# A mixture-of-experts layer on one core: the first slot's picks, the row numbers, expert 2's load and the shares are put elsewhere in the program

## The chip, the cores and the metric

The kernel runs on one core of a Trainium2 chip. The core has a matrix engine (TensorE, in the rows PE, with its weight loads as PEld), a vector engine (VectorE, DVE), an activation engine (ScalarE, ACT), a general engine (GpSimd, POOL) and SyncE (SP), which only issues DMA transfers here. Each runs its own program in order and waits on semaphores for the others. The metric is the device time of one execution in microseconds (us), lower is better.

## The reference

```python
x: [32, 32, 256]                       # 1024 tokens of 256 numbers
c = x @ W.T + scaling[adapter] * (x @ A[adapter].T) @ Bm[adapter].T    # conditioning: one of 8 adapters of rank 16 per batch row
logits = c @ w_gate.T                  # 8 experts
weights = softmax_integer(logits)      # fixed-point exp
top_w, top_i = top_k(weights, 2); top_w /= top_w.sum()
for e in range(8):                     # hidden size 704
    h = silu(c @ w1[e].T) * (c @ w3[e].T)
    out += combine[:, e:e+1] * (h @ w2[e].T)
return x + out
```

All in float32.

## The kernel before

**Precision.** Every large product is made of three passes: an operand is split into a high part (a rounded copy, made by ScalarE) and a low part (the value less its high part, made by VectorE or GpSimd), and TensorE adds high x low, high x high and low x high.

**Prologue.** TensorE makes the adapters' products, the logits and the conditioned rows `c` (`conditioned(b)`, four times two tiles of 128 tokens, in the banks `gu`). ScalarE copies them out (`c_copy`) and stores them to DRAM (`cond_rows`). From the logits VectorE makes the two chosen experts of each token (`picked`), and TensorE their ranks within an expert (`ranks`, 9 small products, L1095 to L1099, in the bank `xt`). VectorE then has two jobs, both in one program order: the polynomial of the integer softmax (L779 to L785), which is wanted only for the shares late in the kernel, and the positions (L789 to L808: `filled`, `based`, `base_of`, `pos`, `pos_i`). From the positions it makes one-hot arrays (`hot_s`, `hot_r`, `tok_s`, L811 to L816), from which TensorE makes the row numbers (`src`, L1113, 16 products, then `src_i` by VectorE, L832), and `picks` (L819), by which TensorE takes the rows of slot 0 straight out of `c_rows` (L1122) into `xt`.

**Slots.** The 2048 choices are sorted by expert into 23 slots of 128 rows. Slots 1 to 3 are gathered from `cond_rows` by their row numbers (`gather`, L457, three indirect DMAs of GpSimd, semaphores `rows_in`). Slots from 4 on are scattered by position to `slot_rows` in DRAM (`send`, L474, 16 indirect DMAs, two per token tile, `c_sent`) and loaded from there. `EARLY_TILES` says how many token tiles GpSimd sends ahead of the gathers. The gathers wait for `src_ready` and for the stores of `cond_rows`.

**Items.** Each slot has three items `i` (hidden columns 256, 256 and 192), 69 in all. In item i TensorE runs `gate_up(i)` (L1163 with the high rows, L1172 with the low ones), in every second of three items `turn_slot(s+1)` (L1143, transposes the next slot's rows, wants `rows_in`), `turn_hidden(i-1)` (L1179, wants VectorE's `hid`) and `down(i-2)` (L1202 to L1204, wants VectorE's `h_lo`). ScalarE runs `silu(i)` (L624), every third item `slot_hi` (L567), `hidden_hi(i-1)` (L567) and, in the first nine items, the high parts of experts 2 and 3 (`expert_hi`). VectorE runs `hidden(i)` (L878), every third item `slot_lo` (L870), `hidden_lo(i-1)` (L893) and `slot_out` (L899); between them it also makes the low parts of experts 0 and 1 (`expert_lo`, L861, and `expert_tail_lo`, L866) and `destinations()` (L841 to L853). The expert low parts that come ahead of item 0 on VectorE are those of expert 0 and the first of expert 1; `expert_lo(1, 1)` stands behind `hidden(0)`.

**Weights.** SyncE loads an expert's weights in three pieces (512, 896 and 640 KB) and two tails (64 KB each), `raw_weights(e)`, L372 and L374. Expert 1 lies in the tile `rows`, expert 3 in `raw_low`, the others in `raw`, where piece 0 waits for `raw_free[0]`, piece 1 for `raw_free[1]` and piece 2 for `w_ready`. Expert 2's load stands behind waits for `xt_done` (slot 0's product) and `rows_in[1]` (the first gather). ScalarE's `expert_hi(3, 1)` in item 7 waits for all of `c_sent`, since its target overlays `c_rows`.

**End.** The last 3 slots are not scattered but joined by products with one-hot arrays (`join`, L1220); GpSimd fetches their shares (`share`) by indirect DMA. `weights_of_choices` makes the shares in parts behind late items. VectorE then adds `x` (L970) and SyncE stores.

Of the kernel before, what the change touches and what calls it, by code (L numbers as in the profile page):

```python
# [68 lines left out]
EARLY_TILES = 2  # L69
# [7 lines left out]
SHARES_AT = ITEMS - 19  # L77
SHARES_BEHIND = 15
# [22 lines left out]
def moe_kernel(nc, x_dram, pack_dram, idx_dram, w_dram, wtail_dram, comb_dram, out_dram):  # L101
# [4 lines left out]
    with ExitStack() as ctx:  # L106
# [245 lines left out]
        turned_logits = ht[0][:, 0:2 * TILES * EXPERTS]  # L352
        rank_cols = TILES * EXPERTS
# [5 lines left out]
        def _(sp):  # L359
# [200 lines left out]
        def _(act):  # L560
# [93 lines left out]
            for i in range(ITEMS + 1):  # L654
# [27 lines left out]
        def _(dve):  # L682
# [65 lines left out]
            def full(i):  # L748
                return rt[:, i, :]
# [39 lines left out]
            chain(nc.vector.tensor_scalar(filled[:, :], xt[:, rank_cols:rank_cols + EXPERTS], 1.0 / P,  # L789
# [7 lines left out]
            chain(nc.vector.tensor_tensor(by_tile(full(other)), by_tile(xt[:, 0:rank_cols]),  # L797
                                          base_of[:, :].unsqueeze(1).broadcast_to([P, TILES, EXPERTS]), ALU.add))

            beside(nc.vector.scalar_tensor_tensor(first_pos[:, :], by_tile(full(other))[:, :, 0], 1.0,  # L800
                                                  picked[:, 0:TILES, 0], ALU.add, ALU.mult))
# [29 lines left out]
            dve.wait_ge(src_done, 1)  # L831
            nc.vector.tensor_copy(src_i[:, :], ht[1][:, src_at:src_at + SLOTS + 1]).then_inc(src_ready, 1)  # L832
# [81 lines left out]

            def weights_of_choices(part):
                by_choice = weight[:, :].rearrange("p (k t) -> p k t", t=TILES)
                if part == 0:
                    chain(nc.vector.tensor_scalar(rs[:, total, :], rs[:, total, :], 1.0, None, ALU.max))
# [4 lines left out]
                if part == 1:  # L923
# [15 lines left out]
            slot_lo(0)  # L939
            expert_lo(0, 2)  # L940
            expert_tail_lo(0).then_inc(w_ready, 1)
            expert_lo(1, 0)
            for i in range(ITEMS + 2):
# [15 lines left out]
                if SHARES_AT <= i < SHARES_AT + 4:  # L959
                    weights_of_choices(i - SHARES_AT)  # L960
# [13 lines left out]
        def _(pe):  # L974
# [120 lines left out]
            nc.tensor.matmul(xt[:, 0:rank_cols], before[:, :], picked[:, 0:TILES, :].rearrange("p t e -> p (t e)"),  # L1095
# [222 lines left out]
```

## Time and profile before

| what | value |
|---|---|
| median of 3 runs | 209.16 us (209.13 to 210.77) |
| the profiled execution's own time | 210.03 us |
| its span | 207.9 us |
| TensorE busy | 196.5 us (95%), 1241 instructions |
| VectorE busy | 105.9 us (51%) |
| ScalarE busy | 82.9 us (40%) |
| GpSimd busy | 136.0 us (65%) |
| mean DMA rate | 179 GB/s |

The span runs from the first to the last instruction on the core; the rest of an execution's time lies around it. TensorE is busy nearly throughout, with its few gaps in the first 60 us; from there to 194 us it has none that the profile lists. Groups below are lines of a timeline: start, duration, engine, line, operation, tile written from tiles read, count, and in brackets the idle time before it and what ended it. The same group may hold several instructions, of which the duration is the sum.

### The profile page before, as it was taken

What the parts mean: (1) busy time and instruction counts of PE and PEld (TensorE: products, weight loads), DVE (VectorE), ACT (ScalarE), POOL (GpSimd) and SP (SyncE); (2) the same over time, 40 slices, a digit from 0 to 9 for tenths busy, and PEclk for the clock granted to TensorE, in tenths of its full rate; (3) what the DMA queues carried; (4) which work ended last, traced back from release to release, by engine and by line L of the source; (5) the groups of instructions that cost most, each with busy time, mean ns of one, the idle gap of its engine ahead of it and who ended that gap; (6) DMA issues with size and microseconds to landing.
All of it is one profiled execution on the core that took longest, in us unless ns stands there. A gap on an engine that the chain in (4) does not pass through costs nothing.

```text
span 207.9 us, 3939 instructions
## 1 busy us (share of the span) xinstructions
PE 196.5 (95%) x1241; PEld 173.2 (83%) x1241; DVE 105.9 (51%) x305; ACT 82.9 (40%) x225; POOL 136.0 (65%) x116
## 2 busy tenths in 40 slices
PE   7699998799979999999999999999999999999990
PEld 6488987588868998899889888998888988888880
DVE  0578899954244453345435443544365434456632
ACT  2566582349472333243333333333323432355400
POOL 8200075877999949999999999994144375394000
PEclk9799999999999999999999999999999999999997
DMA  5999991999389990364455436004111212056005
GB/s 134 408 358 341 328 353 55 311 388 408 123 272 334 353 334 23 116 205 151 129 166 189 129 113 215 28 25 172 58 50 50 66 41 76 28 180 223 3 0 203
DMA packets 23330, 37.12 MB, mean 179 GB/s; under 512 B 2096, under 2 KB 17712, under 8 KB 23184
## 3 DMA queue, kind: packets, MB, share of 16 engines
q1 hardware_dynamic: 19680, 30.15, 43.6%
q0 software_dynamic: 1968, 5.12, 7.1%
q10 hardware_dynamic: 1664, 1.61, 2.4%
q8 instruction: 12, 0.20, 0.4%
q14 instruction: 6, 0.05, 0.1%
HBM read 25.45 MB, written 11.41 MB: 177 GB/s over the span
## 4 chain that ended last, share of the span: by engine, by line
PE 77%; DVE 9%; DMA 4%; POOL 3%; ACT 3%; issue 2%; DVEq 0%; SPq 0%; POOLq 0%
PE gu L1163 25%; PE gu L1172 12%; PE ya L1202 7%; PE ht L1179 7%; PE ya L1203 6%; PE ya L1204 6%; DMA x<-x_t 3%; POOL slot_rows L474 3%; PE xt L1143 2%; PE gu L1220 2%; PE xt L1122 2%; DVE w_all L861 2%; DMA slot_rows<-c_rows,pos_i 1%; ACT w_all L567 1%; PE ya L1197 1%
## 5 line engine op out<-in xcount | busy, mean ns | idle before, releaser
L1163 PE MATMUL gu<-w_all,xs_hi 128*128 (+2 forms) x276 | 70.4, 376 | 0.5 <-issue 0.5
L878 DVE TENSOR_TENSOR hid<-gu,sg 128x256 f32<-128x256 f32 x46 | 19.5, 425 | 64.8 <-ACT sg L624 64.8
L1163 PEld LDWEIGHTS gu<-w_all,xs_hi 128*128 128x128 f32 x276 | 46.6, 188 | 4.7 <-issue 0.7
L463 POOL TENSOR_TENSOR w_all<-raw,w_all 128x1024 fp32r<-128x1024 f32 (+2 forms) x15 | 46.9, 3138 | 0.1
L624 ACT ACTIVATE sg<-gu 128x256 f32<-128x256 f32 x46 | 17.7, 385 | 72.9 <-PE gu L1172 72.9
L1172 PE MATMUL gu<-w_all,xs_lo 128*128 (+1 forms) x138 | 40.5, 374 | 0.0
L1202 PE MATMUL ya<-w_all,h_hi 128*128 (+1 forms) x115 | 38.3, 333 | 0.4 <-DVE h_lo L893 0.4
L493 POOL DMA_INDIRECT expert_rows<-rows,dst_i x20 | 19.8, 991 | 22.6 <-DVE hid L878 12.7
L474 POOL DMA_INDIRECT slot_rows<-c_rows,pos_i x16 | 17.3, 1084 | 23.7 <-DVE pos_i L808 19.1
L1203 PE MATMUL ya<-w_all,h_hi 128*128 (+1 forms) x115 | 32.7, 285 | 0.0
L1204 PE MATMUL ya<-w_all,h_lo 128*128 (+1 forms) x115 | 32.2, 280 | 0.0
L893 DVE TENSOR_TENSOR h_lo<-ht,h_hi 128x256 fp32r<-128x256 f32 x69 | 28.6, 415 | 1.0 <-ACT h_hi L567 1.0
L1172 PEld LDWEIGHTS gu<-w_all,xs_lo 128*128 128x128 f32 x138 | 25.6, 188 | 3.8
L1179 PE MATMUL ht<-ident,hid 128*128 128x128 f32 x138 | 26.4, 273 | 2.0 <-DVE hid L885 1.0
L567 ACT ACTIVATE h_hi<-ht 128x256 fp32r<-128x256 f32 x69 | 26.8, 388 | 2.2 <-PE ht L1179 2.2
L1179 PEld LDWEIGHTS ht<-ident,hid 128*128 128x128 f32 x138 | 18.5, 141 | 6.7 <-DVE hid L885 1.5
L1202 PEld LDWEIGHTS ya<-w_all,h_hi 128*128 128x128 f32 x115 | 21.6, 188 | 2.5 <-issue 1.3
L1203 PEld LDWEIGHTS ya<-w_all,h_hi 128*128 128x128 f32 x115 | 21.8, 190 | 0.2
L1204 PEld LDWEIGHTS ya<-w_all,h_lo 128*128 128x128 f32 x115 | 21.7, 189 | 0.0
L522 POOL CAST w_all<-raw 128x1024 fp32r<-128x1024 f32 (+2 forms) x12 | 16.7, 1399 | 3.0 <-DMA raw<-expert_weights 2.9
L883 DVE TENSOR_TENSOR hid<-gu,sg 128x128 f32<-128x128 f32 x23 | 6.7, 291 | 16.5 <-ACT sg L629 16.5
L628 ACT ACTIVATE sg<-gu 128x128 f32<-128x128 f32 x23 | 6.4, 277 | 21.7 <-PE gu L1172 21.7
(194 smaller groups left out, 279.1 us busy)
## 6 DMA issues: line engine op xcount, KB each, us to landing
raw<-expert_weights SPq DMA_DIRECT2D x6, 896.0 KB, 6.2
raw<-expert_weights SPq DMA_DIRECT2D x6, 640.0 KB, 5.7
raw<-expert_weights SPq DMA_DIRECT2D x6, 512.0 KB, 4.1
slot_rows<-zeros SPq DMA_DIRECT2D x1, 2432.0 KB, 16.0
expert_rows<-zeros SPq DMA_DIRECT2D x1, 2048.0 KB, 14.0
rows<-expert_rows SPq DMA_DIRECT2D x8, 256.0 KB, 4.7
rows<-slot_rows SPq DMA_DIRECT2D x1, 1152.0 KB, 8.6
cond_rows<-c_rows ACTq DMA_DIRECT2D x4, 256.0 KB, 4.9
```

The costliest lines, as they stand in the source:

```text
L463: return nc.gpsimd.tensor_tensor(lo_part(e, cols), from_raw(e)[:, cols], as_f32(hi_part(e, cols)), ALU.subtract)
L474: nc.gpsimd.indirect_dma_start(out=xs_dram[:, :], out_offset=bass.IndirectOffsetOnAxis(ap=pos_i[:, j:j + 1], axis=0), in_=c_rows[:, t, :], ...
L493: nc.gpsimd.indirect_dma_start(out=y_dram[:, :], out_offset=bass.IndirectOffsetOnAxis(ap=dst_i[:, s:s + 1], axis=0), in_=rows[:, s, :], in ...
L567: return nc.scalar.activation(out, in_, ACT.Copy)
L878: nc.vector.tensor_tensor(hid[i % HBUFS][:, :].rearrange("p (a b) -> p a b", b=P), bank[:, :].rearrange("p (a k b) -> p a k b", k=2, b=P)[ ...
L893: nc.vector.tensor_tensor(h_lo[i % HBUFS][:, :], ht[i % 2][:, 0:2 * P], as_f32(h_hi[i % HBUFS][:, :]), ALU.subtract).then_inc(h_lo_ready, 1)
L1163: nc.tensor.matmul(out, stay_hi[:, kc * P:(kc + 1) * P], moving(at, part + first + kc * P, n), start=kc == 0 and part == HI_COLS, stop=False)
L1172: last = nc.tensor.matmul(out, stay_lo[:, kc * P:(kc + 1) * P], moving(at, first + kc * P, n), start=False, stop=kc == KC - 1)
L1179: last = nc.tensor.transpose(ht[i % 2][:, q * P:(q + 1) * P], hid[i % HBUFS][:, q * P:(q + 1) * P], ident[:, :])
L1202: nc.tensor.matmul(out, stay_hi, w_l, start=j == q == 0, stop=False)
L1203: nc.tensor.matmul(out, stay_hi, w_h, start=False, stop=False)
L1204: last = nc.tensor.matmul(out, stay_lo, w_h, start=False, stop=False)
```

## The change

- The nine products of the ranks go to the bank `ht[0]` (name `ranks`) instead of `xt`.
- On VectorE the polynomial (8 steps and one sum) leaves its place ahead of the positions, and `first_pos` and `picks` are made first, straight from the ranks. (For expert 0 the base is zero, so the positions of slot 0 are the ranks.)
- On TensorE the product of slot 0 (L1122) no longer stands behind the row numbers. The row numbers (`tokens_of_rows`) follow `gate_up(0)`, and `where_rows_belong` moves from item 0 to item 1.
- On VectorE the copy of the row numbers, `src_i`, moves behind `slot_lo(0)`, and `destinations()` from item 0 to item 1.
- GpSimd sends four token tiles (8 indirect DMAs) instead of two (4) ahead of the gathers.
- SyncE's load of expert 2 no longer waits for `xt_done` and `rows_in[1]`.
- The shares are made in six parts from item 47 on instead of four from item 50, with the polynomial as the first three; GpSimd fetches them behind scatter 12 instead of 15.
- The joins take the high part first, and the last layer's first two high parts need not wait for `y_out`.

```diff
-EARLY_TILES = 2
+EARLY_TILES = 4
-SHARES_AT = ITEMS - 19
-SHARES_BEHIND = 15
+SHARES_AT = ITEMS - 22
+SHARE_PARTS = 6
+SHARES_BEHIND = 12
+        ranks = ht[0]
@@ SyncE
             raw_weights(1)
+            raw_weights(2)
             sp.wait_ge(xt_done, 1)
-            sp.wait_ge(rows_in[1], 16)
-            raw_weights(2)
             raw_weights(STAGED_LOW)
@@ VectorE
-            chain(nc.vector.tensor_scalar(full(poly), full(z), EXP_POLY[0], None, ALU.mult))
-            for c in EXP_POLY[1:-1]:
-                chain(nc.vector.scalar_tensor_tensor(full(poly), full(poly), c, full(z), ALU.add, ALU.mult))
...
-            chain(nc.vector.tensor_reduce(rs[:, total, :], by_tile(full(poly)), AX_X, ALU.add))
             dve.wait_ge(ranks_done, 1)
+            chain(nc.vector.scalar_tensor_tensor(first_pos[:, :], by_tile(ranks[:, 0:rank_cols])[:, :, 0], 1.0,
+                                                 picked[:, 0:TILES, 0], ALU.add, ALU.mult))
+            nc.vector.tensor_tensor(picks, row_no[:, :].unsqueeze(1).broadcast_to([P, TILES, P]),
+                                    first_pos[:, :].unsqueeze(2).broadcast_to([P, TILES, P]),
+                                    ALU.is_equal).then_inc(picks_ready, 1)
...
-            dve.wait_ge(src_done, 1)
-            nc.vector.tensor_copy(src_i[:, :], ht[1][:, src_at:src_at + SLOTS + 1]).then_inc(src_ready, 1)
...
             expert_lo(0, 1).then_inc(raw_free[1], 1)
             slot_lo(0)
+            dve.wait_ge(src_done, 1)
+            nc.vector.tensor_copy(src_i[:, :], ht[1][:, src_at:src_at + SLOTS + 1]).then_inc(src_ready, 1)
             expert_lo(0, 2)
...
                 if i == 0:
                     expert_lo(1, 1)
+                if i == 1:
                     destinations()
@@ TensorE
-            pe.wait_ge(hot_ready, 1)
-            for j in range(CHOICES):
-                last = nc.tensor.matmul(ht[1][:, src_at:src_at + SLOTS + 1], hot_r[:, :, j], tok_s[:, :, j],
-                                        start=j == 0, stop=j == CHOICES - 1)
-            last.then_inc(src_done, 1)
...
+            def tokens_of_rows():
+                pe.wait_ge(hot_ready, 1)
+                for j in range(CHOICES):
+                    last = nc.tensor.matmul(ht[1][:, src_at:src_at + SLOTS + 1], hot_r[:, :, j], tok_s[:, :, j],
+                                            start=j == 0, stop=j == CHOICES - 1)
+                last.then_inc(src_done, 1)
...
                 if i == 0:
+                    tokens_of_rows()
+                if i == 1:
                     where_rows_belong()
...
+            pe.wait_ge(y_hi_ready, DIRECT)
+            for b in range(KC):
+                join_part(b, DIRECT - 1, y_hi)
             pe.wait_ge(y_out, SLOTS)
             for b in range(KC * HALVES):
-                join(b, DIRECT - 1, last=True).then_inc(joined, 1)
+                if b >= KC:
+                    join_part(b, DIRECT - 1, y_hi)
+                join_part(b, DIRECT - 1, y_lo, last=True).then_inc(joined, 1)
```

How TensorE's program stands around slot 0's first products, before (`xt<-logits,c_rows` is slot 0's product with the picks, `ht<-tok_s,hot_r` the row numbers, `gu<-w_all` a gate product, `ya<-hot_s,hot_r` where rows belong, `xt<-ident,rows` the turn of slot 1):

```order
L1113 MATMUL ht<-tok_s,hot_r 128x24 [waits hot_ready]
L1113 MATMUL ht<-tok_s,hot_r 128x24 x15
L1122 MATMUL xt<-logits,c_rows 128x128 [waits c_out,picks_ready]
L1122 MATMUL xt<-logits,c_rows 128x128 [waits c_out] x15
L1163 MATMUL gu<-w_all,xs_hi 128x512 [waits c_out,xs_hi_ready,raw_free0]
L1163 MATMUL gu<-w_all,xs_hi 128x512 x3
L1172 MATMUL gu<-w_all,xs_lo 128x512 [waits xs_lo_ready]
L1172 MATMUL gu<-w_all,xs_lo 128x512
L1129 MATMUL ya<-hot_s,hot_r 128x24 x16
L1132 MATMUL ya<-hot_s,hot_r 128x24 x8
L1163 MATMUL gu<-w_all,xs_hi 128x512 [waits c_out,raw_free1]
```

And in the changed kernel, the same stretch of TensorE:

```order
L1120 MATMUL xt<-logits,c_rows 128x128 [waits c_out,picks_ready]
L1120 MATMUL xt<-logits,c_rows 128x128 [waits c_out] x15
L1169 MATMUL gu<-w_all,xs_hi 128x512 [waits c_out,xs_hi_ready,raw_free0]
L1169 MATMUL gu<-w_all,xs_hi 128x512 x3
L1178 MATMUL gu<-w_all,xs_lo 128x512 [waits xs_lo_ready]
L1178 MATMUL gu<-w_all,xs_lo 128x512
L1128 MATMUL ht<-tok_s,hot_r 128x24 [waits hot_ready]
L1128 MATMUL ht<-tok_s,hot_r 128x24 x15
L1169 MATMUL gu<-w_all,xs_hi 128x512 [waits c_out,raw_free1]
```

The row numbers now stand between the gate products of items 0 and 1.

How VectorE's program stands from the first low part of expert 0 to `destinations` (`dst_a`), before (`src_i` was copied further up, ahead of these rows):

```order
L861 TENSOR_TENSOR w_all<-raw,w_all 128x1792 [waits whi_ready]
L870 TENSOR_TENSOR xs_lo<-xt,xs_hi 128x256 [waits xs_hi_ready]
L861 TENSOR_TENSOR w_all<-raw,w_all 128x1280 [waits whi_ready]
L866 TENSOR_TENSOR w_all<-raw,w_all 64x256
L861 TENSOR_TENSOR w_all<-rows,w_all 128x1024 [waits whi_ready]
L878 TENSOR_TENSOR hid<-gu,sg 128x256 [waits silu_done]
L861 TENSOR_TENSOR w_all<-rows,w_all 128x1792 [waits whi_ready]
L841 SCALAR_TENSOR_TENSOR dst_a<-ya,src_i 128x24 [waits src_ready,dst_done]
```

And in the changed kernel:

```order
L851 TENSOR_TENSOR w_all<-raw,w_all 128x1792 [waits whi_ready]
L860 TENSOR_TENSOR xs_lo<-xt,xs_hi 128x256 [waits xs_hi_ready]
L943 CAST src_i<-ht 128x24 [waits src_done]
L851 TENSOR_TENSOR w_all<-raw,w_all 128x1280 [waits whi_ready]
L856 TENSOR_TENSOR w_all<-raw,w_all 64x256
L851 TENSOR_TENSOR w_all<-rows,w_all 128x1024 [waits whi_ready]
L868 TENSOR_TENSOR hid<-gu,sg 128x256 [waits silu_done]
L851 TENSOR_TENSOR w_all<-rows,w_all 128x1792 [waits whi_ready]
L868 TENSOR_TENSOR hid<-gu,sg 128x256 [waits silu_done]
L831 SCALAR_TENSOR_TENSOR dst_a<-ya,src_i 128x24 [waits src_ready,dst_done]
```

The wait for `src_done` now stands between `slot_lo(0)` and the second low part of expert 0, and `dst_a` behind the second `hid`.

## Rows read from the trace of the kernel before

**Rows 1.** Timeline of VectorE, from the polynomial to item 0's hidden rows

```profile
21.25 0.20 DVE L779 TENSOR_SCALAR rt<-rt 128x64 f32<-128x64 f32 x1
...
23.49 0.17 DVE L789 TENSOR_SCALAR filled<-xt 128x8 f32<-128x8 f32 x1
...
25.41 0.18 DVE L808 CAST pos_i<-pos 128x16 uint32<-128x16 uint16 x1
...
27.57 1.22 DVE L819 TENSOR_TENSOR logits<-row_no,first_pos 128x1024 f32<-128x1024 f32 x1
...
30.78 2.00 DVE L861 TENSOR_TENSOR w_all<-raw,w_all 128x1792 fp32r<-128x1792 f32 x1
33.13 0.42 DVE L870 TENSOR_TENSOR xs_lo<-xt,xs_hi 128x256 fp32r<-128x256 f32 x1 [0.35 <-ACT xs_hi L567]
33.48 1.48 DVE L861 TENSOR_TENSOR w_all<-raw,w_all 128x1280 fp32r<-128x1280 f32 x1
34.88 0.41 DVE L866 TENSOR_TENSOR w_all<-raw,w_all 64x256 fp32r<-64x256 f32 x1
...
36.34 0.41 DVE L878 TENSOR_TENSOR hid<-gu,sg 128x256 f32<-128x256 f32 x1
36.68 2.01 DVE L861 TENSOR_TENSOR w_all<-rows,w_all 128x1792 fp32r<-128x1792 f32 x1
...
40.51 0.41 DVE L893 TENSOR_TENSOR h_lo<-ht,h_hi 128x256 fp32r<-128x256 f32 x1
```

**Rows 2.** Timeline of TensorE, from the ranks to item 3

```profile
21.12 0.35 PE L1099 MATMUL xt<-picked,ones 128*128 128x64 f16 x8
...
27.71 1.19 PE L1113 MATMUL ht<-tok_s,hot_r 128*128 128x24 f16 x16 [0.42 <-DVE tok_s L816]
28.84 3.84 PE L1122 MATMUL xt<-logits,c_rows 128*128 128x128 f32 x32
33.20 1.15 PE L1163 MATMUL gu<-w_all,xs_hi 128*128 128x512 f32 x4 [0.52 <-issue]
...
37.71 0.38 PE L1143 MATMUL xt<-ident,rows 128*128 128x128 f32 x2
...
41.96 1.09 PE L1163 MATMUL gu<-w_all,xs_hi 128*128 x4
...
58.31 0.44 PE L1179 MATMUL ht<-ident,hid 128*128 128x128 f32 x2 [1.04 <-DVE hid L885]
```

**Rows 3.** Timeline of ScalarE, the same stretch and the wait in item 7

```profile
28.49 3.07 ACT L567 ACTIVATE w_all<-rows 128x1792 fp32r<-128x1792 f32 x2 [0.44 <-ACT c_rows L567]
32.72 0.38 ACT L567 ACTIVATE xs_hi<-xt 128x256 fp32r<-128x256 f32 x1 [1.16 <-PE xt L1122]
...
55.75 1.70 ACT L567 ACTIVATE w_all<-raw_low 128x1792 fp32r<-128x1792 f32 x1 [2.13 <-DMA slot_rows<-c_rows,pos_i]
```

**Rows 4.** Timeline of GpSimd, sends and gathers

```profile
25.89 1.31 POOL L474 DMA_INDIRECT slot_rows<-c_rows,pos_i  x1 [19.15 <-DVE pos_i L808]
...
32.78 0.99 POOL L457 DMA_INDIRECT rows<-cond_rows,src_i  x1 [1.75 <-DMA cond_rows<-c_rows]
34.07 1.72 POOL L457 DMA_INDIRECT rows<-cond_rows,src_i  x1 [0.30 <-issue]
...
53.07 0.96 POOL L474 DMA_INDIRECT slot_rows<-c_rows,pos_i  x1 [0.30 <-issue]
```

**Rows 5.** Timeline of SyncE's queue: expert 2's load, behind the first gather's landing

```profile
35.58 1.28 SPq L372 DMA_DIRECT2D raw<-expert_weights  x3
```

**Rows 6.** The third gather alone (its issue, landing), by line L457

```profile
L457 POOL DMA_INDIRECT rows<-cond_rows,src_i x1: 1152/1152/1152, 36.1 to 36.1; - x1
...
DMA to landing us min/median/max: 7.5/7.5/7.5
```

**Rows 7.** By stretch: busy us (count) of PE, PEld, DVE, ACT, POOL; PEclk; DMA share; GB/s

```profile
5.20:10.40 5.20, 3.49 (x11) 2.43 (x11) 2.85 (x8) 2.62 (x4) 1.54 (x12) 0.75 1.04 408
36.00:41.00 5.00, 3.79 (x25) 2.92 (x23) 4.90 (x15) 1.54 (x6) 4.15 (x3) 1.00 0.92 291
```

**Rows 8.** Timelines of TensorE and VectorE, the end

```profile
200.80 2.09 PE L1220 MATMUL gu<-w_all 128*128 128x512 f32 x8
...
201.61 2.48 DVE L970 TENSOR_TENSOR raw<-gu,raw 128x512 f32<-128x512 f32 x4 [1.29 <-PE gu L1220]
```

More of the change, by code:

```diff
@@ L796, in _ @@
             chain(nc.vector.tensor_reduce(base_of[:, :], based[:, :, :], AX_X, ALU.add))
-            chain(nc.vector.tensor_tensor(by_tile(full(other)), by_tile(xt[:, 0:rank_cols]),
+            chain(nc.vector.tensor_tensor(by_tile(full(other)), by_tile(ranks[:, 0:rank_cols]),
                                           base_of[:, :].unsqueeze(1).broadcast_to([P, TILES, EXPERTS]), ALU.add))
-            beside(nc.vector.scalar_tensor_tensor(first_pos[:, :], by_tile(full(other))[:, :, 0], 1.0,
-                                                  picked[:, 0:TILES, 0], ALU.add, ALU.mult))
             chain(nc.vector.tensor_tensor(masked[:, :, :], mask[:, :, :],
@@ L917, in weights_of_choices @@
                 if part == 0:
+                    chain(nc.vector.tensor_scalar(full(poly), full(z), EXP_POLY[0], None, ALU.mult))
+                    for c in EXP_POLY[1:3]:
+                        chain(nc.vector.scalar_tensor_tensor(full(poly), full(poly), c, full(z), ALU.add, ALU.mult))
+                if part == 1:
+                    for c in EXP_POLY[3:-1]:
+                        chain(nc.vector.scalar_tensor_tensor(full(poly), full(poly), c, full(z), ALU.add, ALU.mult))
+                if part == 2:
+                    chain(nc.vector.tensor_scalar(full(poly), full(poly), EXP_POLY[-1], -0.5, ALU.add, ALU.add))
+                    chain(nc.vector.tensor_scalar(full(poly), full(poly), ROUND_POSITIVE, ROUND_POSITIVE,
+                                                  ALU.add, ALU.subtract))
+                    chain(nc.vector.tensor_reduce(rs[:, total, :], by_tile(full(poly)), AX_X, ALU.add))
+                if part == 3:
                     chain(nc.vector.tensor_scalar(rs[:, total, :], rs[:, total, :], 1.0, None, ALU.max))
@@ L1094, in _ @@
             pe.wait_ge(picked_ready, 1)
-            nc.tensor.matmul(xt[:, 0:rank_cols], before[:, :], picked[:, 0:TILES, :].rearrange("p t e -> p (t e)"),
+            nc.tensor.matmul(ranks[:, 0:rank_cols], before[:, :], picked[:, 0:TILES, :].rearrange("p t e -> p (t e)"),
                              start=True, stop=False, skip_group_check=True)
@@ L1215, in slot_code, with join_part, join @@
                 return code, pe.snap(((code + (RING_SHIFT - 1)) & (RING - 1)) * SLOT_COLS)
-            def join(b, l, first=False, last=False):
+            def join_part(b, l, part, first=False, last=False):
                 h, c = b // KC, b % KC
-                for part in (y_lo, y_hi):
-                    ins = nc.tensor.matmul(gu[b][:, :], part[:, l, c * P:(c + 1) * P], hot_out[:, l, tok_of(h)],
-                                           start=first and part is y_lo, stop=last and part is y_hi,
-                                           skip_group_check=True)
-                return ins
+                return nc.tensor.matmul(gu[b][:, :], part[:, l, c * P:(c + 1) * P], hot_out[:, l, tok_of(h)],
+                                        start=first, stop=last, skip_group_check=True)
+            def join(b, l, first=False):
+                join_part(b, l, y_hi, first=first)
+                join_part(b, l, y_lo)
             def turn_sent(t):
```

19 lines of the change are left out of this document (6 added, 13 removed).

## Prediction

> **What bounds the kernel now.** I read the busy shares first: TensorE is the bound, so what counts is where it waits. The waits and the chain put nearly all of its gaps between 27 and 59 us. TensorE's timeline there shows a gap of 0.42 us for the one-hot arrays and 0.52 us ahead of the first gate product, then one of 1.04 us at 58.31 [rows 2]. Between 37.7 and 42 us it also waits for VectorE, whose timeline shows why: from 33.13 us to item 0's `h_lo` at 40.51 us VectorE runs with no idle time listed, and `down(0)` and with it item 3 (41.96 us) hang on that `h_lo` [rows 1, 2]. The gap at 58.31 comes from ScalarE, which in item 7 stood 2.13 us waiting for the last send, landed at 55.75 [rows 3]. So the front end has three limits in turn: the chain that makes slot 0, VectorE's backlog of low parts up to 40.9 us, and GpSimd's sends up to 55.7 us. Whatever shortens the first is worth something only if the second ends sooner too.
>
> **The change, part by part.**
>
> *Slot 0's chain.* The ranks end at 21.12 + 0.35 = 21.47 us [rows 2]. The polynomial took VectorE from 21.25 to 23.49 [rows 1]. Now `first_pos` and `picks` follow the ranks: 0.17 (taken as the row of 128x8 at 23.49) + 1.22 [rows 1] gives 22.9 us, so `picks` is ready long before TensorE ends the conditioned rows (its gap began at 27.71 - 0.42 = 27.29 [rows 2]). Without the 1.19 us of row numbers and the gap, slot 0's product runs from about 27.2 to 31.0 (3.84 us), against 32.7: 1.7 us sooner [rows 2]. But ScalarE has two high parts of expert 1 ahead of `slot_hi(0)`, 28.49 + 3.07 = 31.56 us [rows 3]. So `xs_hi` starts at 31.5 instead of 32.72, and the first gate product at about 32.0 instead of 33.20. The gain at this point is 1.2 us.
>
> *VectorE.* Its positions start at 22.9 instead of 23.49, so `pos_i` comes 0.6 to 0.7 us sooner (24.8), and without `picks` and `src_i` behind them `expert_lo(0, 1)` runs at 30.78 - 0.6 - 1.2 - 0.1 = 28.9 to 30.9 [rows 1]. Then it waits for `xs_hi` to 31.9 and runs `slot_lo(0)` to 32.3. Now the moved piece bites. `src_i` waits for the row numbers, and these stand behind `gate_up(0)`: gate products to 33.4 (from 33.20 the next work of TensorE before began about 1.45 later), plus 1.13 to 1.19 us [rows 2], 34.6 us. VectorE idles 2.3 us in front of the low parts. In the old trace the stretch from the 128x1280 row at 33.48 to `h_lo` at 40.51 was 7.03 us of unbroken work [rows 1], all of it still there in the changed kernel (only `destinations` is now behind the second `hid`). So `h_lo` starts no sooner than 34.7 + 7.03 = 41.8 instead of 40.51: **1.3 us late**, and item 3 with it. What is queued behind the waiting `src_i` is just what TensorE wants next, and the 1.2 us gained at item 0 is lost there. This term is sure as far as the rows go.
>
> *The first gather.* TensorE's work from 33.20 to the turn of slot 1 at 37.71 is 4.51 us [rows 2]; with the row numbers in it, it reaches the turn at 32.0 + 4.5 + 1.1 = 37.6. It needs `rows_in[1]`. Before, the gather was issued at 32.78 [rows 4] and SyncE, which waits for it, went on at 35.58 [rows 5], so it landed in 2.8 us with the DMA engines quiet. Now GpSimd sends 8 times ahead of it. The first send came 0.48 us after `pos_i` started (25.41, 25.89), so now at about 25.3; each takes 0.96 + 0.30 [rows 4]; the ninth place is at 25.3 + 8 x 1.27 = 35.5. The issues also stretch while VectorE subtracts: the second gather took 1.72 us instead of 0.96, ending 0.96 after the VectorE piece at 33.48 was through (1.48 us) [rows 1, 4]. Two or three such pieces (`expert_lo(0, 1)`, `(0, 2)`, `(1, 0)`) meet the sends now, each up to 1.3 us. I take 37.4, between 35.5 and 38.1. And SyncE no longer holds expert 2 back: pieces 0 and 1 go early and do little harm (down by 35.5), but piece 2 waits for expert 0's last low part, now about 36.5, and expert 3's load (2 MB) follows it, so some 2.8 MB start just ahead of the gather. The nearest row is the third gather, issued 0.5 us behind the start of such a load: 7.5 us to landing [rows 5, 6]. The other end is 2.8 us. That gives a landing between 38.3 (35.5 + 2.8) and 45.6 (38.1 + 7.5). Less lies ahead of it than ahead of the third gather (0.8 instead of 2.2 MB), so I take 5.1, landing at 42.5. From the turn of slot 1 the chain ran 37.71 to item 3 with VectorE late; without that lateness (turn, `xs_hi`, `slot_lo`, `h_lo`, `down(0)`, by the same durations) it is about 2.5 us. VectorE's own lateness covers a landing up to 40.8. At 42.5 item 3 starts at 45.0: **1.7 us more**.
>
> *TensorE's clock.* Between 37.6 and 42.5 TensorE would do nothing. In the stretch of 5.2 to 10.4 us it was busy 3.49 us and its granted clock was 0.75 of full; in 36 to 41, busy 3.79 us, it stayed at 1.00 [rows 7]. 0.75 over 5.2 us is 2.6 us at the lower of the two levels (1.2 GHz). A gap of almost 5 us is far more than either stretch had, so I expect one fall, costing about half of a stretch of that length, with part of it waiting anyway: **1.3 us**, bounds 0 and 1.7.
>
> *The sends.* The gathers come 4.6 us later and 8 instead of 12 sends follow them. By the same cadence and stretching the last starts at about 52 instead of 53.07 [rows 4] and lands near 54.7. ScalarE, then itself late by over 1 us, needs it about then. The gap at 58.31 goes: **1.2 us back** (1.04 listed, 0.16 on its edge) [rows 2, 3].
>
> *Shares, end.* Nine steps of 0.2 us each [rows 1] move into items 47 to 49, at most 0.75 us an item, under gate products that leave VectorE half idle. I cost them at nothing. If that cover were gone they would cost 2.2 us. The joins: before, the first of four banks was ready after 2 of 8 products, now after 3. VectorE's four adds of 0.62 us are longer than its products (0.24 each), so all shift [rows 8]: **0.2 us** lost. Nothing waited for `y_out` there.
>
> Sum: 1.3 + 1.7 + 1.3 - 1.2 + 0.2 = +3.3 us. The profiled execution took 210.03 us with a span of 207.9, 0.9 above the median of 209.16; a difference carries over to the median: 212.5.
>
> **The rivals.**
>
> *The gather is in time (0.30).* Then VectorE's 1.3 us stands alone: 1.3 - 1.2 + 0.2 = +0.3, 209.5 us. For it: 2.8 us from issue to landing in a quiet queue, and 128 KB is little. A sharing of the engines by turns would add no more than the gather's own data time again, 0.4 us at the 291 GB/s of [rows 7], and with the issue at 37.4 that lands at 40.6, still under 40.8. Against it: the 7.5 us [rows 6]. The Trainium skill ("DMA: Bandwidth & Descriptors", Queues, rings and completion order) says that each DMA engine goes round its queues packet by packet, which is this sharing; the row of 7.5 us does not look like it, though three gathers and sends then stood in one queue.
>
> *Late, but the clock holds (0.10).* 3.3 - 1.3 = +2.0, 211.2 us.
>
> *Faster (0.07).* The row numbers would have to reach VectorE without holding it, and the 1.2 us won at item 0 to go through to item 3: -1.2 - 1.2 + 0.2, 206.9 us. It decides at `h_lo` of item 0: at 39.3 us or sooner. Against it stand the 7 us of unbroken VectorE work [rows 1].
>
> *Much later (in the forecast's 0.53).* With 7.5 us the landing is 44.9, item 3 2.4 us later again, 215 us.
>
> **How the numbers follow.** The forecast, a late gather with a fallen clock, has 0.53 and its own range of 211.0 to 215.2. About 1% (2.1 us) is what a measurement of this kernel can tell from no change. Faster by over 1% is the third rival, 0.07. Within 1% (207.1 to 211.2) are the gather in time and half of the held clock, 0.35. Slower 0.58. The range of 8 in 10 runs from 209.1, which takes in the gather in time, to 215.2.
>
> **What would show it.** Right: `xs_hi` at 31.5, `src_i` at 34.7 with 2 us idle before it, `h_lo` of item 0 at or after 41.8, the turn of slot 1 with a wait of several us on the gather, a granted clock under 1 between 40 and 47 us, no wait at item 8. Wrong: the turn of slot 1 without a wait, or VectorE reaching `h_lo` before 40.5.

## The result, and the profile of the changed kernel

The changed kernel takes 213.85 us in the median of 10 runs (212.12 to 215.16), the kernel before 210.20 us in the median of 10 runs beside them (209.13 to 210.86). The ratio is 1.018, with a 95% interval of 1.014 to 1.022: slower by 3.65 us or 1.8%. In some executions beside the experiments the kernel before took 212.3 to 214.4 us; the ratios leave executions that slow out on both sides, so a ratio is not simply the quotient of two medians. The forecast was 212.5 with a range of 209.1 to 215.2, and "slower" had 0.58. The execution in the profile took 213.66 us, its span is 211.5; before, 210.03 and 207.9.

From the page of the changed kernel: the engines' busy shares, and TensorE's busy share and granted clock in 40 slices (5.3 us each).

```profile
span 211.5 us, 3939 instructions
...
PE 196.3 (93%) x1241; PEld 173.8 (82%) x1241; DVE 106.2 (50%) x305; ACT 82.9 (39%) x225; POOL 136.9 (65%) x116
...
PE   7599979089999999999999999999999999999992
PEclk9999999559999999999999999999999999999999
```

TensorE ran the same number of products in nearly the same busy time (196.3 us, before 196.5), and its granted clock is about half of full in the eighth and ninth slice (37 to 48 us), where it was 1.00 before in 36 to 41 us [rows 7]. Its timeline from the ranks to item 3, with the last joins (columns as in [rows 2]):

```profile
20.46 0.35 PE L1104 MATMUL ht<-picked,ones 128*128 128x64 f16 x8
...
26.47 3.74 PE L1120 MATMUL xt<-logits,c_rows 128*128 128x128 f32 x32
...
31.27 1.16 PE L1169 MATMUL gu<-w_all,xs_hi 128*128 128x512 f32 x4 [1.06 <-issue]
...
32.74 1.23 PE L1128 MATMUL ht<-tok_s,hot_r 128*128 128x24 f16 x16
...
43.04 0.69 PE L1149 MATMUL xt<-ident,rows 128*128 128x128 f32 x2 [6.04 <-DMA rows<-cond_rows,src_i]
...
43.81 1.63 PE L1169 MATMUL gu<-w_all,xs_hi 128*128 128x384 f32 x4
...
47.58 1.41 PE L1169 MATMUL gu<-w_all,xs_hi 128*128 x4
...
205.22 2.09 PE L1225 MATMUL gu<-w_all 128*128 128x512 f32 x8
```

The turn of slot 1, which waited for nothing before (37.71 us [rows 2]), stands 6.04 us waiting for the first gather. Item 3 starts at 47.58 instead of 41.96 [rows 2].

VectorE and ScalarE in the changed kernel, where [rows 1] and [rows 3] have their counterparts:

```profile
20.91 0.17 DVE L782 SCALAR_TENSOR_TENSOR first_pos<-ht,picked 128x8 f32<-128x8 f32 x1 [0.36 <-PE ht L1104]
21.11 1.23 DVE L784 TENSOR_TENSOR logits<-row_no,first_pos 128x1024 f32<-128x1024 f32 x1
...
34.00 0.18 DVE L943 CAST src_i<-ht 128x24 uint32<-128x24 f32 x1 [2.38 <-PE ht L1128]
34.10 1.48 DVE L851 TENSOR_TENSOR w_all<-raw,w_all 128x1280 fp32r<-128x1280 f32 x1
...
40.49 0.16 DVE L843 SCALAR_TENSOR_TENSOR share_at<-ya,share_at 128x3 uint32<-128x3 f32 x1
...
44.18 0.43 DVE L860 TENSOR_TENSOR xs_lo<-xt,xs_hi 128x256 fp32r<-128x256 f32 x1 [3.53 <-ACT xs_hi L568]
44.61 0.42 DVE L883 TENSOR_TENSOR h_lo<-ht,h_hi 128x256 fp32r<-128x256 f32 x1
...
206.26 2.48 DVE L975 TENSOR_TENSOR raw<-gu,raw 128x512 f32<-128x512 f32 x4 [1.52 <-PE gu L1225]
```

```profile
30.80 0.36 ACT L568 ACTIVATE xs_hi<-xt 128x256 fp32r<-128x256 f32 x1
...
59.39 1.71 ACT L568 ACTIVATE w_all<-raw_low 128x1792 fp32r<-128x1792 f32 x1
```

VectorE waits 2.38 us for the row numbers, has done its low parts and `destinations` by 40.65 us (the last row ahead of its next idle time, 40.49 + 0.16), and then waits again, 3.53 us, for what TensorE's late turn gives it. ScalarE's wait for the sends in item 7 is gone.

GpSimd and SyncE's queue:

```profile
28.71 2.31 POOL L475 DMA_INDIRECT slot_rows<-c_rows,pos_i  x1 [0.30 <-issue]
...
36.72 1.19 POOL L458 DMA_INDIRECT rows<-cond_rows,src_i  x1 [0.30 <-issue]
```

```profile
22.02 14.25 SPq L374 DMA_DIRECT2D raw<-expert_weights  x3
...
37.62 1.53 SPq L374 DMA_DIRECT2D raw_low<-expert_weights  x3
```

The first gather is issued at 36.72 (before 32.78 [rows 4]), while the last piece of expert 2 is on its way and expert 3's load follows at 37.62. It is through at 43.04: 6.3 us from issue to the turn that waits for it.

### The profile page after: what moved, and what is told of

Same layout as the page of the kernel before. It is cut to its first block, busy times and chain, and to the rows that moved or that the text cites. A ratio compares the mean times of both kernels' runs of the same rounds, so it can differ in the third digit from the quotient of the medians.

```text
span 211.5 us, 3939 instructions
## 1 busy us (share of the span) xinstructions
PE 196.3 (93%) x1241; PEld 173.8 (82%) x1241; DVE 106.2 (50%) x305; ACT 82.9 (39%) x225; POOL 136.9 (65%) x116
## 4 chain that ended last, share of the span: by engine, by line
PE 82%; DMA 7%; POOL 3%; ACT 3%; issue 1%; DVE 1%; SPq 0%; ACTq 0%; DVEq 0%
PE gu L1169 27%; PE gu L1178 14%; PE ya L1208 8%; PE ht L1185 7%; PE ya L1209 7%; PE ya L1210 6%; DMA x<-x_t 4%; POOL slot_rows L475 3%; DMA rows<-cond_rows,src_i 3%; PE xt L1149 2%; PE gu L1225 2%; PE gu L1040 2%; PE ya L1203 1%; PE ya L1202 1%; ACT w_all L568 1%
## 5 line engine op out<-in xcount | busy, mean ns | idle before, releaser
L1169 PE MATMUL gu<-w_all,xs_hi 128*128 (+2 forms) x276 | 71.4, 380 | 1.1 <-issue 1.1
L1169 PEld LDWEIGHTS gu<-w_all,xs_hi 128*128 128x128 f32 x276 | 47.5, 192 | 5.3 <-issue 1.2
L475 POOL DMA_INDIRECT slot_rows<-c_rows,pos_i x16 | 18.0, 1128 | 22.4 <-DVE pos_i L803 17.8
L1208 PEld LDWEIGHTS ya<-w_all,h_hi 128*128 128x128 f32 x115 | 21.9, 191 | 2.0 <-issue 0.7
L1185 PEld LDWEIGHTS ht<-ident,hid 128*128 128x128 f32 x138 | 19.0, 143 | 4.1
L1209 PEld LDWEIGHTS ya<-w_all,h_hi 128*128 128x128 f32 x115 | 22.1, 192 | 0.0
L1149 PE MATMUL xt<-ident,rows 128*128 128x128 f32 x44 | 8.7, 279 | 6.0 <-DMA rows<-cond_rows,src_i 6.0
```

Source lines behind the costliest of these rows:

```text
L475: nc.gpsimd.indirect_dma_start(out=xs_dram[:, :], out_offset=bass.IndirectOffsetOnAxis(ap=pos_i[:, j:j + 1], axis=0), in_=c_rows[:, t, :], ...
L1169: nc.tensor.matmul(out, stay_hi[:, kc * P:(kc + 1) * P], moving(at, part + first + kc * P, n), start=kc == 0 and part == HI_COLS, stop=False)
L1185: last = nc.tensor.transpose(ht[i % 2][:, q * P:(q + 1) * P], hid[i % HBUFS][:, q * P:(q + 1) * P], ident[:, :])
L1208: nc.tensor.matmul(out, stay_hi, w_l, start=j == q == 0, stop=False)
L1209: nc.tensor.matmul(out, stay_hi, w_h, start=False, stop=False)
```

## The experiments

The first four experiments ran on one chip, the next four on a second and the last three on a third, each time beside the kernel before. Its median there was 210.4, 209.9 and 210.0 us, counted as the ratios count it, so the chips hardly differ. Times are compared by their ratio to it, and places in the program by the profiles. A profile is one execution, and its early part moves as a whole: the ranks stand between 20.05 and 21.45 us in the 13 profiles, with no relation to the edits (the kernel before has 21.12, e6 with the same program up to there has 20.32).

Two theories stood behind the first four. **Theory G**: the gather is late, by the place behind 8 sends and by the load beside it, and the clock falls in the gap. **Theory V**: what counts is VectorE's wait in front of `src_i`. They share the same item 3, so each experiment takes away one thing.

### The load held back again (e1)

```diff
             raw_weights(1)
-            raw_weights(2)
             sp.wait_ge(xt_done, 1)
+            sp.wait_ge(rows_in[1], 16)
+            raw_weights(2)
             raw_weights(STAGED_LOW)
```

> The changed kernel with expert 2's load put back behind the waits for slot 0's product and the first gather (semaphores xt_done and rows_in[1]); the 8 sends ahead of the gathers stay. Theory (the gather is late because it stands ninth and because expert 2's and 3's pieces start just ahead of it): the gather is issued at 36.7 as in the changed kernel but lands in about 3 us instead of 6.3, the turn of slot 1 starts near 39.9 instead of 43.0; VectorE is then the limit (h_lo of item 0 at 41.1 instead of 44.6), so 3.5 us less, more if the clock holds: 208.5 to 210.5. Rival (the wait of VectorE for the row numbers is the loss, the gather's landing does not depend on the load): no change, 213.9.

Measured: 211.54 us, ratio 1.000 (0.996 to 1.005). Timelines of GpSimd, TensorE and SyncE's queue:

```profile
37.68 1.19 POOL L459 DMA_INDIRECT rows<-cond_rows,src_i  x1 [0.30 <-issue]
...
40.65 0.69 PE L1150 MATMUL xt<-ident,rows 128*128 128x128 f32 x2 [2.68 <-DMA rows<-cond_rows,src_i]
...
40.67 1.29 SPq L374 DMA_DIRECT2D raw<-expert_weights  x3
```

Issued 1 us later than in the changed kernel (its ranks too came 1 us later, 21.45), the gather is there 2.97 us after instead of 6.3. The load beside it costs 3.3 us of landing. Item 3 starts at 45.19, 2.4 us sooner, and the profiled execution is 2.06 us shorter (211.60 against 213.66). That is less than I expected (3.5 us): the median of 211.54 lies over my 208.5 to 210.5. It is 2.3 us under the changed kernel's 213.85 and 1.1 us over the kernel before on this chip (210.4), of which the ratio shows nothing. What is left of the loss is the clock, which still fell (0.52 in 39 to 45 us), and the gather's place (2.68 us of wait). Behind the gather, though, stands VectorE's own lateness:

```profile
41.79 0.43 DVE L861 TENSOR_TENSOR xs_lo<-xt,xs_hi 128x256 fp32r<-128x256 f32 x1 [0.17 <-ACT xs_hi L569]
```

It waited only 0.17 us for what the late turn gave it. A gather still sooner would have brought `h_lo` of item 0 forward by no more than that. `h_lo` came at 42.22, or 41.2 with the ranks where the changed kernel has them; I had expected 41.1.

### Two token tiles ahead of the gathers (e2)

```diff
-EARLY_TILES = 4
+EARLY_TILES = 2
```

> The changed kernel with 2 token tiles (4 sends) ahead of the gathers instead of 4 (8), expert 2 still loaded early. Theory: the gather is issued as soon as the row numbers are there, about 34.4, ahead of the start of piece 2's load near 36, and lands at 37.5 to 38.5; turn of slot 1 without a long wait; item 3 near 43.5 instead of 47.6, clock mostly at full, but 12 sends then follow the gathers, the last lands near 57 and ScalarE's wait in item 7 comes back with about 2 us: 209.5 to 211. Rival (the load alone holds the gather, its place among the sends does not matter): landing still over 41, under 1 us gained.

Measured: 211.86 us, ratio 1.003 (0.999 to 1.008).

```profile
34.83 1.99 POOL L458 DMA_INDIRECT rows<-cond_rows,src_i  x1 [3.96 <-DVE src_i L943]
...
41.08 0.69 PE L1149 MATMUL xt<-ident,rows 128*128 128x128 f32 x2 [3.72 <-DMA rows<-cond_rows,src_i]
...
58.90 1.70 ACT L568 ACTIVATE w_all<-raw_low 128x1792 fp32r<-128x1792 f32 x1 [2.32 <-DMA slot_rows<-c_rows,pos_i]
```

(GpSimd, TensorE, ScalarE.) With 4 sends the gather goes out 1.9 us sooner, held by VectorE's `src_i` instead. But it still takes 6.25 us, where I had expected a landing between 37.5 and 38.5 and 209.5 to 211 us: an earlier issue does not get it past the load. Part of the 6.25 is the issue itself, 1.99 us instead of 1.19, beside a low part of VectorE; from its end to the use it is 4.26 us, in the changed kernel 5.13. The wait of item 7 is back, 2.32 us. The two parts (sends, load) thus act mostly apart: one sets when the gather goes out, the other how long it takes.

### The row numbers first (e3)

```diff
+            tokens_of_rows()          # TensorE, behind slot 0's product
...
-                if i == 0:
-                    tokens_of_rows()
...
-            slot_lo(0)
             dve.wait_ge(src_done, 1)
             nc.vector.tensor_copy(src_i[:, :], ...).then_inc(src_ready, 1)
+            slot_lo(0)
```

> The changed kernel with the row numbers made right behind slot 0's product, ahead of the gate products of item 0, and src_i copied ahead of slot_lo(0); 8 sends and early load stay. VectorE then has no wait of 2.4 us in front of the low parts. Theory: the gather still stands behind 8 sends and is issued near 36.5, the load of piece 2 starts 2 us sooner, so it lands at 42.5 to 43.5 and nothing is gained: 213 to 214.5. Rival (VectorE's wait for the row numbers is the loss): 2 us or more gained, 211.5 or less.

Measured: 215.26 us (4 runs), ratio 1.019 (1.008 to 1.030), no better than the changed kernel, and a little over my 213 to 214.5. VectorE now waits once, 1.04 us, ahead of its low parts, instead of 1.02 and 2.38 us, and nothing came of it:

```profile
38.78 0.99 POOL L458 DMA_INDIRECT rows<-cond_rows,src_i  x1 [0.31 <-issue]
...
45.21 0.69 PE L1151 MATMUL xt<-ident,rows 128*128 128x128 f32 x2 [8.60 <-DMA rows<-cond_rows,src_i]
```

Theory V falls as the account of this loss. VectorE went on without a pause, and then idled 7.38 us behind the same gather, 6.4 us from issue to use. (That its lateness is there all the same, hidden under the gather's, e1 shows.) The time was in the queue of GpSimd: from the first send to the gather it was 13.47 us (from 25.31) instead of 12.17 (from 24.55), since VectorE's low parts now ran without a pause beside the sends and stretched four of the eight.

### TensorE kept busy through the gap (e4)

```diff
                 if i == 1:
                     where_rows_belong()
+                    for _ in range(24):
+                        nc.tensor.matmul(gu[3][:, :], zeros[:, :], wide_zeros, start=True, stop=True)
```

The 24 products of zeros go to a bank whose next user overwrites it; they stand just ahead of the turn of slot 1.

> The changed kernel with 24 products of zeros (128x512) in front of the turn of slot 1, into a bank that nobody reads there, so that TensorE is busy for 5.6 of the 6 us in which it waits. It prices the clock. Theory: the granted clock stays at 1.00 from 38 to 48, the 5.1 us of work between 43.0 and 48.15 take half: 2 to 2.5 us less, 211.5. Rival (the work in that stretch is bound by ScalarE, VectorE and the loads anyway): under 0.7 us less.

Measured: 212.03 us, ratio 1.006 (1.000 to 1.011). First the changed kernel's stretch of 38 to 48 us, then the same of e4 (columns as in [rows 7]), and the rows of e4's TensorE:

```profile
38.00:48.00 10.00, 4.96 (x19) 4.78 (x20) 4.87 (x16) 1.54 (x5) 7.72 (x7) 0.50 0.98 345
```

```profile
38.00:48.00 10.00, 9.62 (x53) 7.97 (x52) 6.25 (x18) 1.99 (x8) 7.86 (x8) 1.00 0.98 346
```

```profile
36.99 5.69 PE L1255 MATMUL gu<-zeros 128*128 128x512 f32 x24
...
45.75 1.09 PE L1169 MATMUL gu<-w_all,xs_hi 128*128 x4
```

The gather is used at 43.06, as in the changed kernel (43.04), and item 3 starts at 45.75 instead of 47.58. With the same landing, the fallen clock costs 1.8 us up to there, and 0.3 us more within item 3, which takes 2.33 us to the next item's start instead of 2.64: 2.1 us, of the 2 to 2.5 that I expected. In the changed kernel TensorE had the lower of its two levels (1.2 GHz) from 38 us, 1 us after it fell idle, until item 3 had begun.

### Each part alone on the kernel before (e5, e6)

e5 is the kernel before with `raw_weights(2)` taken from behind its two waits and put behind `raw_weights(1)`, which is the changed kernel's order. e6 is the kernel before with `EARLY_TILES = 4`.

> The kernel before with one part of the change: expert 2's load no longer waits for xt_done and the first gather. All else as before (4 sends, row numbers first). Pieces 0 and 1 then start near 22 and 33, piece 2 and expert 3 at 35.3, as in before. Theory (a gather issued ahead of the load's bulk is hardly hurt, under it it takes 6.3 us): piece 1 (896 KB) is under way when the first gather is issued at 32.8, so it lands between 36.5 and 39 instead of 35.6, the turn of slot 1 comes up to 1.5 us late but VectorE's backlog covers most of it: 0 to 1 us slower than before. Rival (early load harmless by itself): no change and landing at 35.6.

> The kernel before with another part of the change: 8 sends ahead of the gathers. Expert 2's load still waits for the first gather. Theory: gather issued at 36.5 to 37.5, lands 3 us later in a quiet queue (39.5 to 40.5), turn of slot 1 about 2.5 us late, h_lo of item 0 near 41.5 instead of 40.5, a fall of the clock possible, while the last send lands 1 us sooner and the wait in item 7 shrinks: within 1.5 us of before. Rival (a gather behind 8 sends takes its 6 us whatever the load): landing near 43, 2 us or more slower.

Measured: e5 211.96 us, ratio 1.010 (1.006 to 1.014); e6 213.82 us (4 runs), ratio 1.015 (1.007 to 1.024). Of e5:

```profile
33.82 2.14 POOL L456 DMA_INDIRECT rows<-cond_rows,src_i  x1 [2.67 <-DMA cond_rows<-c_rows]
...
40.57 0.44 PE L1142 MATMUL xt<-ident,rows 128*128 128x128 f32 x2 [2.57 <-DMA rows<-cond_rows,src_i]
```

Of e6:

```profile
39.03 0.99 POOL L457 DMA_INDIRECT rows<-cond_rows,src_i  x1 [0.30 <-issue]
...
41.80 0.69 PE L1143 MATMUL xt<-ident,rows 128*128 128x128 f32 x2 [4.73 <-DMA rows<-cond_rows,src_i]
```

Each part alone is slower, and both by more than I expected (0 to 1 us, and within 1.5 us). In e5 the gather goes out 1 us after its old place and takes 6.75 us, 2.14 of them its issue; I had expected a landing between 36.5 and 39. It had waited 2.67 us for the stores of `cond_rows`, instead of 1.75 [rows 4]. The execution in e5's profile took 213.94 us, 2 us over e5's median, so its rows are the weaker ones here. In it item 3 starts 1.3 us later than before (43.26), and the larger part of its loss comes later: a wait of 2.67 us at 61.10 where the kernel before has 1.04 [rows 2], and a clock at 0.50 in 64 to 66 us. In e6 it takes 2.77 us, as before, but is issued at 39.03, 6.25 us later than at 32.78 [rows 4]. That is more than I expected (36.5 to 37.5). From the first send at 25.09 it is 13.9 us, of which 8 times 1.26 are 10.1; nearly all the rest is that four of the eight took 2.30, 1.87, 1.16 and 1.96 us instead of 0.96, each beside a subtraction of VectorE.

### The parts that give something, without the two that cost (e7 to e10)

e7 keeps the changed kernel's early picks, the shares and the joins. It puts the row numbers as in e3, the load as in e1, two tiles as in e2, `expert_lo(0, 2)` ahead of `slot_lo(0)`, where VectorE has to wait anyway, and expert 3's high parts, with the wait for all sends, three items later. e8 is e7 with piece 0 of expert 2 loaded early and only the rest behind the first gather:

```diff
                 for k, cols in enumerate(PIECES):
+                    if e == 2 and k == 1:
+                        sp.wait_ge(rows_in[1], 16)
...
-                if 6 <= i < 9:
-                    if i == 7:
+                if 9 <= i < 12:
+                    if i == 10:
                         act.wait_ge(c_sent, 16 * CHOICES)
-                    expert_hi(3, i - 6)
+                    expert_hi(3, i - 9)
```

e9 is e8 with `expert_lo(0, 2)` back behind `slot_lo(0)`; e10 is e8 run again.

> The changed kernel with what the theory calls its losses taken out: row numbers right behind slot 0's product and src_i ahead of slot_lo(0), expert_lo(0, 2) ahead of slot_lo(0) in VectorE's idle time, 4 sends, expert 2's load behind the first gather, and expert 3's high parts with their wait for the sends three items later (items 9 to 11). Theory: gather issued at 32.5 and landed by 35.5, h_lo of item 0 near 38 (40.5 before), item 3 near 39.5 (41.96 before), no wait in items 8 and 9, clock at full: ratio to before 0.983 to 0.989, about 3 us faster. Rival (something else holds the front, such as the stores of the conditioned rows or ScalarE): under 1 us faster.

> As e7_all_mended, but piece 0 of expert 2 (512 KB) is loaded early, the other pieces behind the first gather. Theory: piece 0 ends before the gather is issued, the gather is not hurt, and nothing that waits needs piece 0 sooner: same as e7_all_mended within 0.5 us. Rival (even a little load ahead of the gather and of the stores of the conditioned rows delays them): 1 us or more slower than e7_all_mended.

> As e8_mended_piece0_early, but expert_lo(0, 2) stays behind slot_lo(0), where the changed kernel has it. In e8 the fourth send took 3.70 us, as long as VectorE's two low parts on end, and the first gather waited behind it. Theory (an indirect issue cannot begin its work while a long VectorE subtraction runs): the fourth send takes 2.3 us again, all later sends and gathers come up to 1 us sooner, the load of slot 4 (turn waited 1.5 us) too, but VectorE idles 1 us ahead of slot_lo(0) and its backlog ends later: between 0.5 us faster and 1 us slower than e8. Rival (issue times do not depend on VectorE): fourth send unchanged.

> The same kernel as e8_mended_piece0_early, on another day's chip and beside the next one, with more rounds: ratio to before 0.988 to 0.994.

| kernel | us | ratio to the kernel before | 95% |
|---|---|---|---|
| e7 (4 runs) | 208.20 | 0.988 | 0.979 to 0.997 |
| e8 | 208.75 | 0.992 | 0.988 to 0.997 |
| e9 | 209.34 | 0.995 | 0.990 to 0.999 |
| e10 | 209.25 | 0.995 | 0.992 to 0.999 |

All four are a little faster than the kernel before, by 0.5 to 1.2% (the intervals of e9 and e10 end just under 1), e10 by slightly less than I expected; among them nothing can be told apart. GpSimd, VectorE and TensorE of e8:

```profile
29.57 3.70 POOL L477 DMA_INDIRECT slot_rows<-c_rows,pos_i  x1 [0.30 <-issue]
...
34.21 0.99 POOL L460 DMA_INDIRECT rows<-cond_rows,src_i  x1 [0.94 <-DMA cond_rows<-c_rows]
...
29.03 3.41 DVE L853 TENSOR_TENSOR w_all<-raw,w_all 128x1792 fp32r<-128x1792 f32 x2
...
37.35 0.44 PE L1153 MATMUL xt<-ident,rows 128*128 128x128 f32 x2 [0.67 <-DMA rows<-cond_rows,src_i]
...
40.04 1.09 PE L1173 MATMUL gu<-w_all,xs_hi 128*128 x4
...
59.16 0.44 PE L1153 MATMUL xt<-ident,rows 128*128 128x128 f32 x2 [1.49 <-DMA rows<-slot_rows]
```

Item 3 starts 1.9 us sooner than before (41.96 [rows 2]). Three things hold it from more. The fourth send starts at 29.57 and is done at 33.27, 0.8 us behind VectorE's pair of low parts (29.03 + 3.41 = 32.44), and the gather stands behind it. The gather then waits 0.94 us more for the stores of `cond_rows`; in e7, which loads nothing early, it went out at 33.46, right behind the send. And at 59.16 TensorE now waits for slot 4's rows, which come through the later sends. e9 frees the send:

```profile
28.31 2.31 POOL L477 DMA_INDIRECT slot_rows<-c_rows,pos_i  x1 [0.30 <-issue]
...
34.30 1.25 POOL L460 DMA_INDIRECT rows<-cond_rows,src_i  x1 [3.69 <-DMA cond_rows<-c_rows]
```

The send takes 2.31 us instead of 3.70, as expected. But the gather goes out at 34.30 all the same, since it then waits 3.69 us for the stores of `cond_rows`: they are the limit here, and an earlier place in GpSimd's order would not move it. They came no sooner although the ranks did (20.05, in e8 21.30); why is not shown.

e10's profile shows one reason why the gain varies. The same stretch, first of e8, then of e10:

```profile
39.00:42.00 3.00, 3.00 (x20) 2.51 (x19) 2.47 (x5) 1.03 (x5) 2.39 (x3) 1.00 0.93 346
```

```profile
39.00:42.00 3.00, 3.00 (x13) 2.81 (x13) 2.04 (x6) 0.78 (x3) 2.29 (x3) 0.50 0.85 311
...
41.40 1.47 PE L1173 MATMUL gu<-w_all,xs_hi 128*128 x4
```

In e10 the gather was used 0.4 us later (37.75 against 37.35, a wait of 0.95 us instead of 0.67). In one execution the clock held while in the other it fell; item 3 lies 1.36 us apart, so by an estimate from these two profiles about 1 us of it is the clock. In e9 it fell too (0.56 in 38 to 40 us), and its item 3 starts at 41.14, though its gather was used at 37.35 as in e8.

### The changed kernel once more (e11)

> The changed kernel itself, on the same chip as e9 and e10: ratio to before 1.014 to 1.022, turn of slot 1 with a wait of about 6 us, clock at half from about 38 to 48.

Measured: 212.78 us, ratio 1.013 (1.010 to 1.017), a little under what I expected and under the first ratio (1.018), whose interval it touches. The wait is the same, as TensorE's timeline shows:

```profile
43.24 0.69 PE L1149 MATMUL xt<-ident,rows 128*128 128x128 f32 x2 [6.20 <-DMA rows<-cond_rows,src_i]
```

So the loss is 1.3 to 1.8%, its size surer in the waits than in the median.

## Why the prediction was right, step by step

The sign, the mechanism and, within 1.4 us, the time were right. Of the 1.35 us between 212.5 and 213.85, 1.04 is that the kernel before took 210.20 beside these runs and not 209.16. The difference itself, 3.3 forecast and 3.65 measured, is closer than its parts deserve, and that is luck: two of the five terms were too small, by 2 us together at item 3, and two differences that the sum did not have, 0.66 us at the start and 1.0 us at the end, stood against them: 3.3 + 2.0 - 0.7 - 1.0 = 3.6, the difference between the two profiled executions.

- **The prologue.** In the profiled execution the ranks came 0.66 us sooner than before (20.46 against 21.12 [rows 2]), which is within what the profiles vary by there (20.05 to 21.45). The steps below are read with that shift.
- **Slot 0's chain**: `xs_hi` at 30.80, forecast 31.5 less 0.66. Right.
- **VectorE**: `src_i` at 34.00 after 2.38 us idle, forecast 34.7 less 0.66 and 2.3 idle. Its low parts were done at 40.65, so with the gather in time `h_lo` would have come at about 41, forecast 41.8 less 0.66. Right in place. But in the changed kernel the term of 1.3 us lay under the longer wait for the gather, and e3 took VectorE's wait away without a gain. It came out from under it in e1: VectorE was through with its low parts and `destinations` at 41.62, 20.17 us behind the ranks, where before it was ready for slot 1's low rows at 40.18, 19.06 us behind them. That is 1.1 us, of 1.3 forecast. The sum held this and 1.7 us of lateness beyond it, which together are the gather's lateness.
- **The gather's place**: issued at 36.72, forecast 37.4 less 0.66. Right to a tenth. On the kernel before, the same edit alone moved it by more (e6, 39.03) and cost the more of the two, as far as 4 runs and touching intervals can say. One reading behind this term was off: the second gather [rows 4] ended at 35.79, and that is 0.83 us behind the end of VectorE's piece at 34.96, not 0.96.
- **The gather's landing**: forecast 5.1 us, measured 6.3, and 6.25 to 6.75 in e2, e3 and e5. This is the first mis-sized term. I had taken a value between the quiet 2.8 us and the third gather's 7.5 [rows 5, 6], because less data lay ahead. That reasoning did not hold: with the load running no first gather took less than 6.17 us (e4). It makes item 3 1.2 us later than forecast.
- **The clock**: forecast 1.3 us, measured 1.8 by e4 at item 3 and 2.1 with item 3 itself, outside my upper bound of 1.7. This is the second mis-sized term. It was at the lower level for 10 us, where I had reckoned with a stretch like that of 5.2 us [rows 7]. With both, item 3 came at 47.58, forecast 45.0 + 1.3 - 0.66 = 45.6.
- **The sends**: from item 3 to the last joins it was 200.80 - 41.96 = 158.84 us before [rows 2, 8], and 205.22 - 47.58 = 157.64 after. 1.2 us back, as forecast, with no wait in item 7. But 0.3 us of the fallen clock lies in the same stretch, so without it 1.5 us came back.
- **The shares and the joins**: TensorE was busy 133.99 of the 134 us from 62 to 196, which take in the items with the shares, so they cost nothing. VectorE's last adds start 1.04 us behind the joins instead of 0.81 [rows 8]: 0.2 us, as forecast.
- **The end**: VectorE's last adds start at 206.26 instead of 201.61 [rows 8], 4.65 us later. But they end 2.8 us before the end of the span instead of 3.8 (211.5 - 206.26 - 2.48 against 207.9 - 201.61 - 2.48). This 1.0 us was not forecast. It goes with the edits: from the start of the last adds to the end of the span it is 6.2 to 6.3 us in the three kernels with the old end (before, e5, e6) and 5.2 to 5.4 in all ten profiles with the changed one. It lies in the landing of the output's stores (`out_t`): the slowest of the four takes 3.4 us from issue to landing before and in e5 and e6, and 2.3 in the changed kernel. Which edit does that was not tested, so the cause stays open.

Of the rivals, "the gather is in time" is refuted by the 6.04 us. It rested on a sharing by turns, in which the gather would lose only 0.4 us. The load beside it cost 3.3 us (e1). The Trainium skill ("DMA: Bandwidth & Descriptors", Queues, rings and completion order) has each engine go round its queues packet by packet; a rule of that kind may hold, but no reading of it as "a small transfer loses its own data time again" fits these rows. "Late, but the clock holds" is what e4 made (ratio 1.006, 1.000 to 1.011; forecast for it 211.2 us or 1.010 of 209.16). "Faster" needed `h_lo` of item 0 at 39.3 or sooner; in the mended kernel e7 it came at 38.53, and that kernel is faster.

## What to carry over

Before a bulk load is moved ahead of a small indirect gather that TensorE waits for, price the gather with the load beside it: here 6.2 us or more instead of 2.8, even when it was issued 2 us sooner. An indirect send costs its place in GpSimd's queue (1.26 us), and two to three times that where VectorE subtracts meanwhile (2.61 and 4.0 us), so what is wanted first must be issued first. A wait that is put in front of a backlog costs nothing if something else is later still, so find the last of the late ones before paying for the others.

## What the runs showed of the hardware

- **A gather beside a direct load.** The first gather, 128 rows of 1 KB, took 2.77 to 2.97 us from issue to use where no weights were loading (e1, e6, and 2.8 before [rows 4, 5]), and 6.2 to 6.75 us beside them (the changed kernel, e2 to e5), in five kernels. In e7 to e10, issued into a quiet stretch as well, it took 3.05 to 3.83. Where VectorE stretched the issue, that is part of it: from the end of the issue to the use it is 1.8 to 2.4 us without the load, 4.3 and 4.6 in e2 and e5, and 5.0 to 5.4 in the others with the load. The changed kernel's second gather took 8.7 us, so 6.2 to 6.75 us is no fixed price.
- **Indirect issues and VectorE.** One takes 0.96 us, but 2.31 us beside a low part of 2.0 us (27.77 to 29.77 in e9) and 3.70 beside two in a row (e8), ending 0.8 to 0.9 us behind VectorE's end: it looks as if its work is done only when the subtraction is through. The Trainium skill ("GPSIMD Engine Reference", Specifications) says that GpSimd shares its interfaces to SBUF with VectorE, with contention where VectorE's instruction has two inputs there. The rows agree, 2.31 and 3.70 us beside subtractions of two SBUF inputs; that it is a stop and not a slowing is my reading of where the issues end.
- **The clock.** It fell to the lower level beside or just behind a wait at the turn of slot 1 of 6.0 us (the changed kernel), 4.7 (e6), 3.7 (e2), 2.7 (e1), 1.3 (e9) and 0.95 (e10). It held behind waits of 0.70 and 0.67 us (e7, e8), but also behind one of 2.57 us:

```profile
39.00:42.00 3.00, 1.43 (x10) 1.44 (x11) 1.80 (x10) 0.66 (x2) 2.39 (x3) 1.00 0.95 270
```

This is e5, whose turn came at 40.57. So the length of the wait alone does not say whether the clock falls, and one trace can't forecast it. Kept busy, as in e4, it held.
